# Two-layer graph network: TensorE's products of a step reordered, projection split, adjacency loaded by tiles

### What is the reference?

```python
# layer 0 (one graph), Wk[0..2] are 256x256
Xw = X @ Wv + bv
e = leaky_relu((Xw @ aw[:d])[None, :] + (Xw @ aw[d:])[:, None] + ab, 0.2)
alpha = A * exp(e)
transition = alpha / (alpha.sum(-1) + 1e-12)
H = X @ Wk[0] + bk[0] + (transition @ X) @ Wk[1] + bk[1] + (transition @ transition @ X) @ Wk[2] + bk[2]
x1 = layernorm(X + relu(H))
# layer 1
q, k, v = x1 @ Wq.T + bq, x1 @ Wk1.T + bk1, x1 @ Wv1.T + bv1
p = A * exp(q @ k.T)
out = layernorm(x1 + (p / p.sum(-1)) @ v)
```

### Which lines change?

TensorE's order in a regular step was scores, ty2, w12 and w0s interleaved, ty1, three tiles of pv, transposes of x1 of the next graph, the last tile of pv, g and v of the next graph. It becomes ty2 in two pieces around the transposes, g, v, w0s, scores, ty1, w12, pv, all of layer 1 being of graph `it`. The PSUM banks are assigned anew, as two sets of four. The adjacency is loaded in four transfers a graph with a semaphore each. The row of logits of graph 1 is now spread by transfers, which SyncE's queue issues instead of ScalarE's. The lists of ScalarE, VectorE and GpSimd follow the new order; alpha of graph `it+2` is split on GpSimd in step `it` instead of at the head of step `it+1`. In the excerpt, `...` marks what is left out.

```diff
-    SI_FIRST = 2
+    SI_FIRST = 1
...
-        SCORES = [ps[0], ps[2], ps[7], ps[1]]
-        TY2 = [ps[3], ps[4], ps[5], ps[7]]
-        XW12 = [ps[6], ps[1], ps[3], ps[4]]
-        XW0S = [ps[0], ps[2], ps[7], ps[5]]
-        TY1 = [ps[6], ps[0], ps[1], ps[2]]
-        PV = [ps[3], ps[6], ps[4], ps[5]]
-        X1T = [ps[0], ps[1]]
-        G = [ps[2], ps[3]]
-        V = [ps[6], ps[4], ps[5], ps[1]]
...
+        X, Y = ps[0:T], ps[T:2 * T]
+        SCORES, TY1, PV = X, Y, Y
...
+        def ty2_bank(graph, t):
+            return Y[t] if graph == 0 else X[t]
+        def w12_bank(graph, t):
+            return Y[t] if graph == 0 else X[t]
+        def w0s_bank(graph, t):
+            return X[t] if graph <= 1 else Y[t]
+        def x1t_bank(graph, c):
+            return X[c] if graph == B - 1 else Y[c]
+        def g_bank(graph, c):
+            return X[C + c] if graph == B - 1 else Y[C + c]
+        def v_bank(graph, t):
+            return Y[t] if graph == B - 1 else X[t]
...
+            def load_adj(slot, graph, t):
+                load(adj[:, slot, t, :], adj_t[graph].rearrange("(p t) n -> p t n", t=T)[:, t, :], adj_loaded[slot * T + t])
...
+            def spread_si(at):
+                wait(sp, si_blocks_ready, at.si_count(2))
+                sp.dma_start(si_dram.rearrange("o (t b r) -> (o b) t r", t=T, b=4),
+                             si_blocks[0:P:32, :, :]).then_inc(si_stored, 16)
+                wait(sp, si_stored, 16 * at.si_count(2))
+                if at.si_count(2) > 1:
+                    wait(sp, leaky_ready, at.done(1))
+                sp.dma_start(si_row[:, :], si_dram.to_broadcast([P, N])).then_inc(si_loaded, 16)
...
+            def ty2(at, tiles):
+                def operands(j):
+                    wait(pe, y2_lo_ready, at.tile(1, j))
+                    wait(pe, alpha_lo_ready, at.tile(1, j))
...
+            def w0s_product(at):
+                wait(pe, xt_lo_ready, at.done(2))
+                for t in range(T):
...
+                    product(w0s_bank(at.graph(2), t), node_terms(xt_hi, xt_lo, t, w0s_columns)).then_inc(w0s_done, 1)
+            def w12_product(at, tiles=range(T)):
...
+                for t in tiles:
+                    if at.is_step(-1):
+                        wait(pe, u0_ready, at.tile(2, t))
+                    else:
+                        wait(pe, p_exp_ready, at.tile(0, t))
+                    product(w12_bank(at.graph(2), t), node_terms(x_hi, x_lo, t, w12_columns)).then_inc(w12_done, 1)
...
+            def step(at):
+                if at.is_step(-2):
+                    first_w12(at)
+                    w0s_product(at)
+                    first_si(at)
+                elif at.is_step(-1):
+                    second_w0s(at)
+                    layer1_weights(at)
+                    w12_product(at, (0, 1))
+                    ty2(at, range(T))
+                    w12_product(at, (2, 3))
+                    ty1(at)
+                elif at.live(2):
+                    ty2(at, range(T - 1))
+                    x1_transposes(at, 0)
+                    ty2(at, (T - 1,))
+                    g_product(at)
+                    v_product(at)
+                    w0s_product(at)
+                    scores(at)
+                    ty1(at)
+                    w12_product(at)
+                    for t in range(T):
+                        pv(at, t)
+                elif at.live(1):
+                    ty2(at, range(T - 1))
+                    x1_transposes(at, 0)
+                    ty2(at, (T - 1,))
+                    g_product(at)
+                    v_product(at)
+                    ty1(at)
+                    scores(at)
+                    for j in range(T):
+                        for t in range(T):
+                            pv(at, t, (j,))
+                        if j == 0:
+                            x1_transposes(at, 1)
+                elif at.live(0):
+                    g_product(at)
+                    v_product(at)
+                    scores(at)
+                    for j in range(T):
+                        for t in range(T - 1):
+                            pv(at, t, (j,))
+                    pv(at, T - 1)
...
+            def second_step(at):      # ScalarE, step -1
+                round_y1(at, 0)
+                round_y1(at, 1)
+                leaky(at, 0)
+                exp_alpha(at, 0)
+                round_y1(at, 2)
+                leaky(at, 1)
+                exp_alpha(at, 1)
+                round_y1(at, 3)
+                round_alpha(at, 0)
+                xw_tile(at, 0)
+                leaky(at, 2)
...
+            def regular_step(at):     # VectorE
+                y1_and_x1t(at)
+                g_lows(at)
+                v_lows(at)
+                for t in range(T):
+                    u0_tile(at, t)
+                turn_si(at)
+                p_first_half(at)
+                layer0_end(at, lambda: p_split(at, 3))
+                a_mul(at, 0)
+                norm0(at, 0)
+                norm0(at, 1)
+                a_mul(at, 1)
+                norm0(at, 2)
+                norm0(at, 3)
+                a_mul(at, 2)
+                a_mul(at, 3)
+                for t in range(T):
+                    y2_lo_tile(at, t)
+                layer1_end(at)
```

More of the change, by code:

```diff
@@ L245, in graph, with steps @@
                 return self.it + k
-        def steps(eng, step, first):
+        def steps(step, first):
             for it in range(first, B + 1):
-                step(Step(eng, it))
+                step(Step(it))
         def wait(eng, semaphore, count):
@@ L301, in step @@
                 if at.live(0) and at.live(2):
[L302 removed]
+                    wait(sp, r_ready, at.done(0))
                     load_x(at.slot(2), at.graph(2))
[L304 to L305 removed]
+                if at.si_by_dma(2):
+                    spread_si(at)
+                if at.live(0) and at.live(2):
+                    for t in range(T):
+                        wait(sp, p_ready, at.tile(0, t))
+                        load_adj(at.slot(2), at.graph(2), t)
                 if at.is_step(B):
@@ L315, in step @@
                                  out_sb).then_inc(out_stored, 16)
-            steps(sp, step, 0)
+            steps(step, -1)
             sp.wait_ge(out_stored, 16 * (B + 1))
@@ L333, in nodes, with aggregate @@
                 return slice(t * P, (t + 1) * P)
+            def aggregate(dst, a_hi, a_lo, y_hi, y_lo, t, sources=range(T), arrive=None):
+                for j in sources:
+                    if arrive is not None:
+                        arrive(j)
+                    terms = ((a_hi, y_hi), (a_lo, y_hi), (a_hi, y_lo))
+                    for n, (a, y) in enumerate(terms):
+                        last = pe.matmul(dst[:, 0:y.shape[-1]], a[:, j, nodes(t)], y[:, j, :],
+                                         start=(j == 0 and n == 0), stop=(j == T - 1 and n == 2))
+                return last
@@ new lines, in ty2 @@
+            def ty2(at, tiles):
[3 more added lines that the diff above has]
+                for t in tiles:
+                    if at.is_step(-1) and t == 0:
+                        wait(pe, leaky_ready, at.done(1))
+                    elif at.is_step(-1) and t == 1:
+                        pe.wait_ge(m_copied, 3)
+                    aggregate(ty2_bank(at.graph(1), t), alpha_hi[:, at.slot(1), :, :], alpha_lo[:, at.slot(1), :, :],
+                              y2_hi, y2_lo, t, arrive=operands if t == 0 else None).then_inc(ty2_done, 1)
@@ new lines, in x1_transposes @@
+            def x1_transposes(at, k):
+                graph = at.graph(k)
+                wait(pe, h_ready, at.done(k))
+                for c in range(C):
+                    if graph == B - 1:
+                        wait(pe, p_exp_ready, at.tile(k - 1, c))
+                    else:
+                        wait(pe, r2_ready, at.tile(k - 1, c))
+                    for t in range(T):
+                        if c == 0:
+                            wait(pe, x1_ready, at.tile(k, t))
+                        last = pe.transpose(x1t_bank(graph, c)[:, nodes(t)], x1[:, t, nodes(c)], ident[:, :])
+                    last.then_inc(x1t_done, T // C)
@@ new lines, in g_product @@
+            def g_product(at):
+                graph = at.graph(0)
+                if graph == 0:
+                    pe.wait_ge(w1_split, 1)
+                elif graph == B - 1:
+                    wait(pe, p_exp_ready, at.done(-1))
+                else:
+                    wait(pe, r2_ready, at.done(-1))
+                for cc in range(C):
+                    wait(pe, x1t_hi_ready, at.chunk(0, cc))
+                    for c in range(C):
+                        to = g_bank(graph, c)
+                        pe.matmul(to[:, :], m_hi[:, cc, nodes(c)], x1t_hi[:, cc, :], start=(cc == 0), stop=False)
+                        pe.matmul(to[:, :], m_lo[:, cc, nodes(c)], x1t_hi[:, cc, :], start=False, stop=False)
```

(273 more changed lines are left out.)

788 lines of the change are left out of this document (269 added, 519 removed).

### What did one profiled run look like?

One profiled execution on the slowest core, in us unless ns is written; L12 is line 12 of the kernel. 1 busy time (PEld: TensorE's weight loads), 2 busy tenths in 40 slices (PEclk: granted clock), 3 DMA queues, 4 the chain that ended last, 5 costly groups with the idle time before them and its releaser, 6 DMA issues.

```text
span 627.8 us, 12160 instructions
## 1 busy us (share of the span) xinstructions
PE 615.2 (98%) x4200; PEld 569.3 (91%) x4200; DVE 537.8 (86%) x1389; ACT 332.4 (53%) x680; POOL 330.3 (53%) x424
## 2 busy tenths in 40 slices
PE   8999999999999999999999999999999999999995
PEld 7898899999999999989999999999999999999984
DVE  5689798997978889797997979889798997979986
ACT  4555454645536455464655546455464655536434
POOL 0747356473754647455473654647455473624642
PEclk9999999999999999999999999999999999999999
DMA  8511201313022132202313022131211312020001
GB/s 288 215 35 51 90 12 68 118 68 118 10 94 84 68 118 68 90 29 69 117 68 118 1 88 99 68 118 67 81 40 68 119 68 84 2 88 32 33 3 67
DMA packets 14796, 49.05 MB, mean 78 GB/s; under 512 B 2059, under 2 KB 4110, under 8 KB 12686
## 3 DMA queue, kind: packets, MB, share of 16 engines
q1 hardware_dynamic: 11744, 43.79, 19.8%
q10 hardware_dynamic: 2990, 4.49, 2.6%
HBM read 39.85 MB, written 8.42 MB: 77 GB/s over the span
## 4 chain that ended last, share of the span: by engine, by line
PE 86%; DVE 7%; ACT 3%; issue 1%; DMA 1%; POOL 0%; POOLq 0%; ACTq 0%; DVEq 0%
PE bank L360 39%; PE bank L413 12%; PE bank L415 7%; PE bank L328 6%; PE bank L345 4%; PE bank L349 4%; PE bank L344 4%; PE bank L485 2%; PE bank L489 2%; PE bank L486 2%; PE bank L473 2%; DVE p_lo L804 1%; DVE shared L863 1%; DVE alpha L936 1%; PE bank L544 1%
## 5 line engine op out<-in xcount | busy, mean ns | idle before, releaser
L360 PE MATMUL bank<-y_hi,alpha_hi 128*128 128x256 f32 (+1 forms) x512 | 145.1, 283 | 0.9 <-DVE y_lo L804 0.5
L360 PE MATMUL bank<-y_hi,alpha_lo 128*128 128x256 f32 (+1 forms) x512 | 144.7, 283 | 0.0
L360 PE MATMUL bank<-y_lo,alpha_hi 128*128 128x256 f32 x512 | 144.3, 282 | 0.0
L1191 POOL TENSOR_TENSOR alpha_lo<-alpha,alpha_hi 128x512 fp32r<-128x512 f32 x60 | 79.8, 1330 | 87.2 <-ACT alpha_hi L713 84.6
L360 PEld LDWEIGHTS bank<-y_hi,alpha_hi 128*128 128x128 f32 x512 | 97.4, 190 | 3.1 <-DVE y_lo L804 1.0
L360 PEld LDWEIGHTS bank<-y_hi,alpha_lo 128*128 128x128 f32 x512 | 97.2, 190 | 0.6
L360 PEld LDWEIGHTS bank<-y_lo,alpha_hi 128*128 128x128 f32 x512 | 97.4, 190 | 0.0
L360 PE MATMUL bank<-v_hi,p_hi 128*128 128x258 f32 x256 | 73.8, 288 | 0.1
L360 PE MATMUL bank<-v_hi,p_lo 128*128 128x258 f32 x256 | 72.3, 282 | 0.0
L360 PE MATMUL bank<-v_lo,p_hi 128*128 128x256 f32 x256 | 72.0, 281 | 0.0
L936 DVE TENSOR_TENSOR alpha<-alpha,adj_sb 128x512 f32<-128x512 f32 x64 | 59.1, 924 | 3.7 <-ACT alpha L707 3.7
(11 more groups left out here) (148 smaller groups left out, 1860.2 us busy)
## 6 DMA issues: line engine op xcount, KB each, us to landing
adj_sb<-in_adj_t_dram SPq DMA_DIRECT2D x16, 1024.0 KB, 4.8
x_sb<-in_x_dram SPq DMA_DIRECT2D x16, 512.0 KB, 4.1
out_dram<-shared SPq DMA_DIRECT2D x15, 512.0 KB, 3.7
xt<-in_x_t_dram SPq DMA_DIRECT2D x14, 512.0 KB, 5.4
si_row<-si_line ACTq DMA_DIRECT2D x14, 256.0 KB, 3.5
xt<-in_x_t_dram SPq DMA_DIRECT2D x4, 256.0 KB, 5.6
shared<-in_w_all_dram ACTq DMA_DIRECT2D x2, 256.0 KB, 4.2
out_dram<-shared SPq DMA_DIRECT2D x2, 256.0 KB, 2.3
```

Of the source, the lines that this page charges most:

```text
L360: last = pe.matmul(dst[:, 0:y.shape[-1]], a[:, j, nodes(t)], y[:, j, :], start=(j == 0 and n == 0), stop=(j == T - 1 and n == 2))
L1191: pool.tensor_tensor(alpha_lo[:, at.slot(1), t, :], alpha[:, t, :], plain(alpha_hi[:, at.slot(1), t, :]), ALU.subtract).then_inc(alpha_lo_ ...
```

### What were the times without the change?

| what | value |
|---|---|
| median of three runs | 629.51 us |
| profiled execution, own time | 629.82 us |
| profiled execution, span | 627.8 us |
| TensorE matmul busy | 615.2 us (98%), 4200 instructions |
| VectorE busy | 537.8 us (86%) |
| ScalarE busy | 332.4 us (53%) |
| GpSimd busy | 330.3 us (53%) |
| chain that ended last | TensorE 86%, VectorE 7%, ScalarE 3% |

### What happened to the run time?

New time over old: 1.0166, so slower.

The changed kernel takes 639.62 us (median of four runs, 639.43 to 640.56) against 629.42 us: a ratio of 1.0166, with a 95% interval of 1.0148 to 1.0183. It is 10.2 us slower, and outside the range of the prediction. The profiled span grows from 627.8 to 638.5 us, by 10.7 us, while the busy time of TensorE's matmuls is 615.2 us in both traces: all of it is new idle time.

A forecast was written before the change was run, and what follows sets the result against it. The prediction took TensorE's matmul pace to bound the kernel's middle. It summed 629.5 - 3.5 (regular steps) + 1.5 (start) - 0.5 (closing steps) to about 627.0 us, between 621.5 and 633.0.

The forecast's parts named there:

- I expect alpha_lo to arrive just in time for the next aggregation: Regular steps: VectorE, same work reordered with about 4 us of room, was expected to let alpha_lo arrive just in time.
- Splitting it should save 0.14 us a step: Interleaved projection in each regular step: 8.44 us, against 8.30 us for its two parts alone, saving 0.14 us a step.
- The other term: Small delays at the g product should go, as products cover the rounding of x1t: by estimate 0.1 us a step.
- I charge 1.5 us: Start: graph 1's first aggregation opens step 0 about 6 us earlier, its logits' path mostly hidden; 1.5 us lost.
- I put 0.5 us there as gain: Closing steps: they keep the same serial tail, with 0.5 us put down as gain.
- The way to the other side: alpha_lo or y2_lo late by 0.3 us over 14 steps, 4 us stall at step 0: near 634 us; slower: 0.29.

### Why was the prediction wrong?

The prediction was 627.0 us, a gain of 2.4 us; the change measured 639.62 us against 629.42, a loss of 10.2 us. The loss has one main cause. In the new order the first aggregation of layer 0 (ty2) opens the step, where the scores of layer 1 stood, and the last tile of `alpha_lo` that it needs, the low part of the attention weights, is 0.62 us late there: finished at 161.02 us, asked for at 160.40. TensorE waits 15 times for it, 9.0 us in all out of 10.7 us by which the span grew, and the step goes from 37.74 to 38.42 us. With nothing but two of GpSimd's roundings given to ScalarE the kernel took 630.34 us, and with nothing but two adjacency multiplies of alpha moved up VectorE's list it took 630.0 us.

**"I expect alpha_lo to arrive just in time for the next aggregation": this is the step that failed.** It was argued from VectorE's busy time, 33.07 us in a step of 37.80, which says nothing of when the multiplies come. Before, the scores opened the step and gave the splits 5.4 us of cover. The change took that cover away and started the splits in the step before, yet left the multiplies of alpha by the adjacency behind the end of layer 0 on VectorE, which waits for the second aggregation. Tile 0 of alpha was ready at 145.86 us and was multiplied at 150.14. From there two multiplies sit behind norms that wait 2.23 us for a scale from GpSimd, and that scale sits behind GpSimd's first split. Each list is sensible; together they make a chain from the second aggregation to the next first one that is longer than the products that TensorE has in between, 11.28 us of the 512-column projection and of p times v (pv), and the 1.07 us of ty2 that need no last tile: it takes 12.97 us from the end of the second aggregation on TensorE (148.05) to the end of the last split (161.02). VectorE's busy time fell in this kernel, from 537.8 to 525.8 us, while the kernel got slower.

**"Splitting it should save 0.14 us a step": this term was mis-sized, and it would have been small.** The interleaved projection took 8.44 us, and its parts take 2.89 and 5.56 us, 8.45 together: the split saves nothing. The price of a 512-column product was taken from the scores (0.227 us) where in the projection it is 5.56 / 24 = 0.232 us; 258 columns take 2.89 / 24 = 0.120 instead of 0.119. The other term, 0.1 us at the g product, came about in the changed kernel: g takes 2.75 us in its regular steps, and took 2.76 to 2.88 before. (Also, 14 steps of 0.24 us are 3.4 us and not 3.5.) Without the late tile the changed step would be 38.42 - 0.84 = 37.58 us, an estimate from its own trace, 0.16 less than before and so about 2.2 us over 14 steps. No run shows that gain. With the roundings moved, the step is 37.75 us, as g then takes about 2.9 us; with the multiplies moved up, it is 37.72, as ty2 still loses 0.14 us. The two together were not tried.

**"I charge 1.5 us" at the start: about right in size, by luck as to the cause.** Between 24.30 and 46.00 us TensorE was busy for 21.31 us before and for 19.66 us after, 1.65 us less. The largest wait there is 1.8 us for y2's low part at the first aggregation of graph 1, and not for the path through its logits' transfer to alpha_lo, as the prediction had it (alpha_lo adds 0.27 us there).

**"I put 0.5 us there as gain", for the closing steps: no run here takes it apart.** The step's excess over 14 steps (14 x 0.68 = 9.5 us) and the start (1.65 us) make 11.2 us, and the span grew by 10.7, which leaves room for it. The two kernels whose steps were back at 37.72 and 37.75 us measured 0.5 and 0.9 us above the kernel before, which is what start and closing cost together; the prediction had 1.0.

**The way to the other side was named**, `alpha_lo` or `y2_lo` late at the head of each step, at 634 us. It happened, with `alpha_lo`, at more than twice the size: the first three tiles of ty2 take 5.12 us instead of 4.28, 0.84 us more, where 0.3 us was put down. It was given too small a chance, since the sum priced matmuls and did not follow one tile through the lists of three engines.

The smaller transfers of the adjacency and the moved transfer of the logits are not the cause: the two runs that returned to 630 us kept both, and no adjacency multiply in the regular steps waited for a transfer.

The Trainium skill, on its page "Perfetto Trace Analysis" (section "Optimization Strategy"), says that the same gap repeated on the engine that should be saturated can mean that there isn't enough SBUF or PSUM for the next tile. The gap here repeats 15 times and could be read so. The measurement decides otherwise: both cures left every buffer and bank as it was. The same section's advice, to find the semaphore and then make what it waits for start sooner or finish faster, is what they did.

### What carries over to other kernels?

When products are put in a new order on an engine that is always busy, follow the last input of whichever product now comes first, tile by tile, through the lists of all engines that make it; a share of busy time does not tell whether it is late. A producer that gives its result one step ahead needs its own inputs moved ahead in the other engines' lists as well. Where a wait of half a microsecond returns in every step, look for two ways to shorten its chain: less work on its last engine, and an earlier start at its first.

### What did the hardware show that was not expected?

VectorE and GpSimd hold each other up. In the changed kernel (times of its trace in brackets) two norms of 128x256 take 0.73 us when GpSimd is idle (150.75) and 1.69 us when they meet GpSimd's subtraction that runs from 154.24 to 155.52; in the chain the second of them begins at 155.59, just after GpSimd is done. With the multiply of tile 1 moved onto another subtraction, that multiply took 1.69 us instead of 0.69. Where the multiply had begun first (151.39), it took its 0.69 us, and GpSimd's subtraction that began at 151.57 took 1.66 us instead of 1.28. The Trainium skill's page "SBUF — State Buffer" (section "Who interferes with whom") describes it: the two engines share a pair of ports, a two-input VectorE instruction meets GpSimd's reads there, and `tensor_scalar` can take both ports in its faster mode, with the loser blocked and not slowed in proportion. The norms and the moved multiply agree with it; the subtraction that met a multiply lost 0.38 us.

The collision is part of the late chain. The last multiplies stand behind those two norms, and the 0.96 us that the norms lose is more than the 0.62 us by which the last tile is late; by estimate the tile would have been in time without it, which no run tests. The norms of x1 took 0.40 us each on average before, and 0.63 us after.

The mean of an adjacency multiply of alpha over some steps was 936 ns before, 683 ns after the change and 926 ns with the multiplies moved up, for one and the same instruction. VectorE has 1389 instructions before and 1390 after, so the fall of its busy time from 537.8 to 525.8 us is not less work; the durations moved, the multiplies' down and the norms' up.

A 512-column product has no single price: 0.232 us in the projection (w12) and 5.48 / 24 = 0.228 us in the scores of the changed kernel, at a granted clock of 1.00 in both.
